# Reordering TensorE's filler matmuls, value rounds and sums in a fused attention kernel

### What is the reference?

```python
x = x + T[step] @ x
x = x + x @ W1[subject].T + b1[subject]
# attention: 16 heads of 32, queries from seq2, keys and values from x (and one self key per query)
q = (seq2 + b_self) @ Wq + bq
k = concat([x + b_prev, seq2 + b_self]) @ Wk + bk
v = concat([x, seq2]) @ Wv + bv
score_prev = einsum(q, k[:512]) / sqrt(32)        # masked beyond the item's length
score_self = sum(q * k[512:], -1) / sqrt(32)
weights = softmax(concat([score_prev, score_self], -1))
attn = weights[..., :-1] @ v[:512] + weights[..., -1:] * v[512:]
x = x + attn @ Wo + bo
x = x + x @ W3[cat] + b3[cat]
```

### What was edited?

The units' order becomes keys, queries, own values, self keys. The four value rounds of a group stand in two pairs. The self scores and the sums stand behind the last maximum tile, the first filler unit ahead of the first; the negated maxima are made once per group in place of once per tile. On ScalarE the reciprocal, the attended rows and the own values come ahead of the probability tiles; GpSimd's and VectorE's orders follow. T's first two blocks are loaded ahead of the last query fill.

```diff
 U_L1, U_L0 = 0, 6 * C
-U_Q, U_K, U_KSELF, U_VSELF, U_V = (4, 12, 16, 20), (5, 13, 17, 21), (6, 14, 18, 22), (11, 15, 19, 23), (7, 8, 9, 10)
+U_Q, U_K, U_KSELF, U_VSELF, U_V = (4, 13, 17, 21), (5, 12, 16, 20), (6, 15, 19, 23), (11, 14, 18, 22), (7, 8, 9, 10)
 U_FILL = 11
...
                 fill_k(i, 2)
-                fill(i, 3)
                 if not last:
...
                         load_t(i + 1, kc, xb_lo, C * (i + 1) + kc + 1)
+                fill(i, 3)
                 fill_k(i, 3)
...
                 chunk(U_Q[g], kc, lambda h: wq_s[:, h, kc, cols(g)], lambda h: ts_s[:, h, kc],
-                      ((x2_part, C * i + 3), (v_ready, C * i + 4), (prod_ready, G * i + 2), (prod_ready, G * i + 3))[g])
+                      ((x2_part, C * i + 3), (vself_ready, G * i + 1), (prod_ready, G * i + 2), (prod_ready, G * i + 3))[g])
...
                 chunk(U_K[g], kc, lambda h: wk_s[:, h, kc, cols(g)], lambda h: x2_s[:, h, kc],
-                      ((x2_part, C * i + 4), (vself_ready, G * i + 1), (vself_ready, G * i + 2), (vself_ready, G * i + 3))[g])
+                      ((x2_part, C * i + 4), (v_ready, C * i + 4), (vself_ready, G * i + 2), (vself_ready, G * i + 3))[g])
...
                     self_value(i, U_VSELF.index(unit), kc)
-                elif not last:
-                    l0(i + 1, unit - U_L0, kc, ((prod_ready, vself_ready)[(unit - U_L0) % 2], G * i + 4))
+                elif last:
+                    l2_out(i, last, kc % 2, kc // 2)
+                else:
+                    l0(i + 1, unit - U_L0, kc, ((vself_ready, prod_ready)[(unit - U_L0) % 2], G * i + 4))
...
                       (probs_ready, TILES * G * (i + 1)) if m >= 2 else
-                      ((prod_ready, vself_ready)[m], G * i + 4) if last else (x1_sum, C * (i + 1) + m + 3),
+                      ((vself_ready, prod_ready)[m], G * i + 4) if last else (x1_sum, C * (i + 1) + m + 3),
                       sc[m - 2][:, 0] if m >= 2 else None)
...
-                shares = (((1, 2, 1, 2, 1, 1, 1), 4, 2, 0, 1), ((1, 2, 1, 2, 1, 1, 0), 4, 2, 1, 1),
-                          ((1, 2, 1, 2, 1, 1, 0), 4, 2, 1, 1), ((1, 1, 1, 1, 0, 0, 0), 0, 0, 0, 0)) if last else (
-                          ((1, 2, 1, 2, 1, 1, 1), 5, 2, 1, 0), ((1, 2, 1, 2, 1, 1, 0), 4, 2, 1, 1),
-                          ((1, 2, 1, 1, 1, 2, 0), 4, 2, 1, 4), ((1, 2, 1, 2, 1, 1, 0), 4, 2, 1, 1))
+
+                usual = ((1, 1, 1, 1, 1, 1, 0), 2, 2, 2, (1, 1, 1, 1))
+                closing = ((0, 0, 0, 0, 0, 0, 0), 0, 0, 0, (1, 1, 1, 1))
+                shares = (usual, usual, usual, closing if last else usual)
+                beside_next(C)
                 for g in range(G):
-                    between, tail, behind, first, close = shares[g]
+                    between, tail, ahead, behind, within = shares[g]
                     max_tile(g, 0)
...
                         beside_next(between[t - 1])
-                        if t == 1:
-                            self_scores(g)
-                            if g:
-                                begin_sums(g - 1)
-                        if t == TILES - 1 and g:
-                            sums(g - 1)
+                        if t == 3 and g:
+                            begin_sums(g - 1)
                         max_tile(g, t)
                     beside_next(tail)
+                    if g:
+                        sums(g - 1)
+                    self_scores(g)
+                    beside_next(ahead)
                     transpose_rows(g)
...
                     prob_tile(g, 1)
-                    beside_next(first)
+                    beside_next(within[0])
                     prob_tile(g, 2)
+                    beside_next(within[1])
                     prob_tile(g, 3)
+                    prob_tile(g, 4)
+                    beside_next(within[2])
+                    prob_tile(g, 5)
                     weigh(g, 0)
-                    prob_tile(g, 4)
-                    prob_tile(g, 5)
                     weigh(g, 1)
                     prob_tile(g, 6)
+                    prob_tile(g, 7)
                     spread_self(g)
-                    prob_tile(g, 7)
+                    beside_next(within[3])
                     weigh(g, 2)
-                    beside_next(close)
                     weigh(g, 3)
...
                 for m in range(2):
-                    for kc in range(C - 1):
+                    for kc in range(2 if last else 0, C - 1):
                         l2_out(i, last, m, kc)
...
-            def project_q(i, g):
+            def project_q_hi(i, g):
                 if at_start(i) and g == 0:
...
                 act.wait_ge(gemm_ready, units(i) + U_Q[g] + 1)
-                wait(act, ss_ready, G * i + g)
                 wait_stacked(act, qst_in, q_filled, i, g)
...
                                ).then_inc(qhi_ready, 1)
+
+            def project_q(i, g):
+                wait(act, ss_ready, G * i + g)
                 act.activation(q_f[:, :], gb[U_Q[g] % 2][:, :], ACT.Identity, bias=bcol[:, BQ, g:g + 1], scale=SCALE
...
                             x2_keep(m - 1)
+                project_q_hi(i, 0)
                 project_q(i, 0)
...
+                self_values(i, 0)
+
                 for g in range(G):
                     if g < G - 1:
-                        self_values(i, g)
+                        project_k(i, g + 1)
+                        if g == 1 and not last:
+                            x_hi_block(i + 1, 0)
+                            x_hi_block(i + 1, 1)
+                        project_q_hi(i, g + 1)
+                    elif not last:
+                        x_hi_block(i + 1, 2)
+                        x1_next_block(i + 1, 0)
+                    if g:
+                        reciprocal(i, g - 1)
+                    self_weight(i, g)
+                    if g < G - 1:
                         project_q(i, g + 1)
...
                                 hi(at_s[:, 0, n], raw_shared(3, n), w_hi)
-                        if g == 1 and not last:
-                            x_hi_block(i + 1, 0)
-                            x_hi_block(i + 1, 1)
                     elif not last:
-                        x_hi_block(i + 1, 2)
-                        x1_next_block(i + 1, 0)
                         x_hi_block(i + 1, 3)
                     if g:
-                        reciprocal(i, g - 1)
-                    self_weight(i, g)
+                        attended(i, g - 1)
+                    spread_rows(i, g)
                     if g < G - 1:
-                        project_k(i, g + 1)
-                    spread_rows(i, g)
+                        self_values(i, g + 1)
                     for t in range(TILES):
                         prob_tile(i, g, t)
-                        if g and t == 1:
-                            attended(i, g - 1)
-                        if g == G - 1 and not last and t in (3, 5):
-                            x1_next_block(i + 1, 1 + t // 4)
-                    if g == 2:
-                        self_values(i, 3)
+                        if g == G - 1 and not last and t == 5:
+                            x1_next_block(i + 1, 1)
+                            x1_next_block(i + 1, 2)
                 reciprocal(i, G - 1)
...
                     group = G * i + g
-                    pool.wait_ge(probs_used, C * group + 2)
+                    if g == 1 and not last:
+                        pool.wait_ge(rows_in, (HG - 1) * (group + 1))
+                        x_lo_block(i + 1, 0)
+                        x_lo_block(i + 1, 1)
+                    if g == 2 and not last:
+                        pool.wait_ge(t_lo, C * (i + 2))
+                    pool.wait_ge(probs_used, C * group + 1)
+                    pool.wait_ge(probs_ready, TILES * group + 4)
                     add_probs(0, 1, pair_ready)
                     if g < G - 1:
-                        pool.wait_ge(probs_used, C * group + 4)
+                        pool.wait_ge(probs_used, C * group + 3)
+                        pool.wait_ge(probs_ready, TILES * group + 8)
                         add_probs(2, 3, rest_ready)
...
                             split_q(i, g + 2)
-                        if g == 1 and not last:
-                            x_lo_block(i + 1, 0)
-                            x_lo_block(i + 1, 1)
-                        elif g == 2 and not last:
+                        if g == 2 and not last:
                             x_lo_block(i + 1, 2)
...
                 group, c, h0 = G * i + g, t // 2, 2 * (t % 2)
-                n = TILES * group + t + 1
-                dve.wait_ge(m_ready, n)
-                wait(dve, negm_ready, n - TILES)
+                dve.wait_ge(m_ready, TILES * group + t + 1)
+                if t == 0:
+                    wait(dve, negm_ready, group)
                 dve.tensor_reduce(mx[:, c, h0:h0 + 2], sc[t % 2][:, :, :], AX.X, ALU.max).then_inc(red_ready, 1)
-                if t == 0:
```

(43 more changed lines are left out.)

### What does the profiler show before the change?

One profiled execution on the slowest core, in us unless ns is written; L12 is line 12 of the kernel. 1 busy time (PEld: TensorE's weight loads), 2 busy tenths in 40 slices (PEclk: granted clock), 3 DMA queues, 4 the chain that ended last, 5 costly groups with the idle time before them and its releaser, 6 DMA issues.

```text
span 1391.3 us, 18808 instructions
## 1 busy us (share of the span) xinstructions
PE 1345.9 (97%) x6368; PEld 897.5 (65%) x6368; DVE 791.6 (57%) x1243; ACT 583.7 (42%) x855; POOL 567.9 (41%) x240
## 2 busy tenths in 40 slices
PE   6999999999999999999999999999999999999988
PEld 5666568655785557756587565866658666586645
DVE  4376644666445665456654576546764467536653
ACT  4344542454325434254443544434443344523442
POOL 4145450455404644046340663316623265323532
PEclk9999999999999999999999999999999999999999
DMA  6565433653347522565236562363633537243440
GB/s 204 123 146 80 132 113 47 105 81 119 106 59 107 93 98 98 74 94 115 73 108 80 79 151 71 90 87 56 151 106 71 83 45 166 91 77 48 61 121 31
DMA packets 68889, 133.66 MB, mean 96 GB/s; under 512 B 10911, under 2 KB 11039, under 8 KB 66480
## 3 DMA queue, kind: packets, MB, share of 16 engines
q1 hardware_dynamic: 68856, 133.24, 46.6%
HBM read 72.34 MB, written 10.54 MB: 60 GB/s over the span
## 4 chain that ended last, share of the span: by engine, by line
PE 75%; DVE 10%; ACT 8%; issue 5%; POOL 2%; DMA 0%; SPq 0%; ACTq 0%; DVEq 0%
PE gb L407 16%; PE gb L408 15%; PE gb L409 15%; PE sc L564 7%; DVE mx L1089 7%; PE pv L620 7%; PE sc L580 6%; ACT probs L783 6%; PE ms L638 3%; PE pv L590 2%; PE sc L407 1%; ACT at_s L795 1%; PE sc L408 1%; PE sc L409 1%; POOL probs L945 1%
## 5 line engine op out<-in xcount | busy, mean ns | idle before, releaser
L945 POOL TENSOR_TENSOR probs<-probs 128x2048 f32<-128x2048 f32 x80 | 368.5, 4616 | 372.1 <-PE pv L620 370.3
L1089 DVE TENSOR_REDUCE mx<-sc 128x2 f32<-128x1024 f32 x256 | 313.5, 1224 | 132.7 <-PE sc L564 129.8
L783 ACT ACTIVATE probs<-sc 128x1024 f32<-128x1024 f32 x256 | 246.6, 1024 | 41.0 <-PE sc L580 41.0
L580 PE MATMUL sc<-qst,kst 101*128 101x512 f32 x512 | 173.7, 434 | 14.2 <-ACT probs L783 9.2
L564 PE MATMUL sc<-kst,qst 97*128 97x512 f32 x512 | 171.4, 416 | 1.2 <-DVE mx L1089 1.1
L580 PEld LDWEIGHTS sc<-qst,kst 101*128 101x128 f32 x512 | 82.8, 190 | 121.2 <-ACT probs L783 101.4
L942 POOL TENSOR_TENSOR q_lo<-q_f,q_hi 128x512 fp32r<-128x512 f32 x24 | 30.8, 1283 | 299.4 <-ACT q_f L737 299.1
L620 PE MATMUL pv<-probs,v_sb 128*32 128x512 f32 x1024 | 137.2, 608 | 2.8 <-ACT probs L783 2.8
L564 PEld LDWEIGHTS sc<-kst,qst 97*128 97x128 f32 x512 | 88.1, 188 | 68.8 <-issue 28.7
L929 POOL TENSOR_TENSOR qst<-raw,kst 128x512 fp32r<-128x512 f32 x32 | 41.7, 1323 | 119.3 <-ACT kst L727 119.3
L752 ACT ACTIVATE vself<-gb 128x512 f32<-128x512 f32 x32 | 19.1, 598 | 163.4 <-PE gb L409 163.4
(11 more groups left out here) (156 smaller groups left out, 2851.9 us busy)
## 6 DMA issues: line engine op xcount, KB each, us to landing
qst<-q_hi SPq DMA_DIRECT2D x64, 256.0 KB
kst<-k_hi SPq DMA_DIRECT2D x64, 256.0 KB
ts_s<-wo_parts SPq DMA_DIRECT2D x16, 1024.0 KB, 6.0
raw<-in_w_blk SPq DMA_DIRECT2D x36, 256.0 KB, 2.7
raw<-in_Tt SPq DMA_DIRECT2D x32, 256.0 KB, 5.4
qst<-q_lo SPq DMA_DIRECT2D x32, 256.0 KB
kst<-k_lo SPq DMA_DIRECT2D x32, 256.0 KB
out_t<-xres SPq DMA_DIRECT2D x32, 256.0 KB, 2.0
```

Of the source, the lines that this page charges most:

```text
L580: mm = pe.matmul(sc[t % 2][:, j], kst[0:K_ALL, slot, h0 + j, cols(c)], qst[0:K_ALL, slot, h0 + j, :], start=True, stop=True)
L783: act.activation(probs[:, t // 2, 2 * (t % 2):2 * (t % 2) + 2], sc[t % 2][:, :, :], ACT.Exp).then_inc(probs_ready, 1)
L945: pool.tensor_tensor(probs[:, c], probs[:, c], probs[:, other], ALU.add).then_inc(ready, 1)
L1089: dve.tensor_reduce(mx[:, c, h0:h0 + 2], sc[t % 2][:, :, :], AX.X, ALU.max).then_inc(red_ready, 1)
```

### How fast was the old version?

| | before |
|---|---|
| median of 3 runs | 1393.97 us (1392.8 to 1394.52) |
| the profiled execution's own time | 1393.15 us |
| its span in the trace | 1391.3 us |
| granted TensorE clock, mean | 0.998 of full speed |
| TensorE matmul busy | 1345.9 us (97%) |
| VectorE busy | 791.6 us (57%) |
| ScalarE busy | 583.7 us (42%) |
| GpSimd busy | 567.9 us (41%) |
| chain that ended last | PE 75%, DVE 10%, ACT 8%, issue 5%, POOL 2% |

### Faster or slower?

Faster: a run takes 1.3% less time than it did.

| | before | after |
|---|---|---|
| median | 1394.24 us (4 runs) | 1376.29 us (4 runs, 1375.69 to 1377.08) |
| ratio of the two, 95% interval | | 0.9874 (0.9856 to 0.9891) |
| span of the profiled execution | 1391.3 us | 1374.1 us |
| granted TensorE clock, mean | 0.998 | 0.995 |

A forecast was written before the change was run, and what follows sets the result against it. TensorE was taken to bound the kernel in 32 rounds of about 28 us: 1394 - 29 (blocks) - 7 (ScalarE) + 13 (VectorE waits) = 1371, stated as 1370 us, range 1353 to 1389 us.

The forecast's parts named there:

- The pairs and the sums: Value rounds paired and sums put ahead of self scores: 88 column-tiled blocks fewer at 0.33 us, 29 us saved.
- ScalarE's pace: Probability stage: attended rows' 0.69 us step moves ahead of tiles, four fillers between them; 0.3 us in 24 rounds, 7 us saved.
- The 0.33: One column-tiled fp32 matmul block less saves 0.13 + 0.20 us, the latter from the score tile behind it.
- The row that it cited: Profile row 2, cited for TensorE waiting for the next probability tile behind ScalarE's attended-rows step.
- VectorE needs 1.25 us for a maximum tile: Maximum stage: VectorE's period stays 0.08 us over TensorE's 1.17; five tiles, 32 rounds, 13 us of new waits.
- The chain through exponential, transposition and spreading: Behind the self scores, after the maxima are negated once: two plus two filler chunks (2.8 us) were expected to be just enough cover.
- the strongest way to the other side: Exponential, transposition and spreading not covered, reciprocal and attended rows now standing ahead: 1 us more wait per round, about 1402 us.

### Why was the prediction right, and where its steps were off?

The prediction was 1370 us (1353 to 1389), 24 us faster; measured were 1376.3 us, 17.9 us faster. Direction and range held. Of its terms one was 1.6 times too large, one eight times, one was far too small, one came near by another mechanism, and two losses were missing. The pairs and the sums had been put at 29 us and measured about 14; ScalarE's pace had been put at 7 us and measured about 25. These errors and the missing losses nearly cancel, so that the total came within 6 us is in part luck.

The main cause of the gain is the probability stage, the eight tiles of a group whose exponentials ScalarE takes. Before, ScalarE did eight exponentials and, between the second and third, the 0.69 us step of the attended rows of the last group, and TensorE waited for the next exponential. After, that step is done ahead, and four filler chunks (three matmuls of 512 columns each, work for the next group) stand among the tiles in place of two, so that TensorE alone sets the pace. At an equal number of fillers the stage is about 1.3 us shorter in groups 1 to 3. With that one step put back between the tiles the changed kernel took 1393.0 us, within 0.2% of the kernel before: in the finished arrangement its place decides over about 16 of the 18 us. It does not do so alone. With this step alone moved early, and VectorE's normalisation that it needs with it, the kernel before took 1387.8 us, 8 to 9 us less, of which the stage of group 1 shows 0.43 of the step's 0.69 us. That a lone value round had covered the rest is the likely reason.

Step by step:

- Forecast: one block of column-tiled fp32 matmuls less is worth 0.33 us; pairing the value rounds (the four blocks of a group in which the probabilities weigh the values) makes two fewer per group, 64 in all, 21 us. The mechanism is right, the size was not. With the pairs taken apart again the probability stage of the changed kernel grew by 0.42 us for two blocks, 0.21 us each: 13 us in 32 groups. Of these only 6 to 8 us reached the total (1383.9 us), as the other part fell into the wait for the keys' copies in group 0 and a wait behind the heads. The 0.33 took 0.20 us from the link of the tile behind the block in the chain of waits, 0.67 against 0.47 us; but the starts in the timeline move apart only by 0.10 us there (0.57 against 0.47 us). The rest of such a link hangs on an end that the profile models.
- Forecast: the sums (the denominators of the last group) put ahead of the self scores save another 24 blocks, 8 us. This failed. With a filler chunk moved between the two the last group of an item took at most 0.05 us more, so joining them is worth about 1 us. The self scores are not column-tiled (128 x 128 in the timeline, the sums 128 x 32), so there was no second block of the same kind to join. The self scores took 0.88 us before and 0.91 us behind the sums, and the step that opens the sums, which had followed the self scores, now stands alone and brings its own two gaps of 0.10 us. That this test kernel was 6 to 8 us slower in all is no support: in groups 1 and 2 it also made the next queries ready later, which held up the reciprocal behind them on ScalarE and made the transposition wait (4.7 us in place of 1.2 in all).
- Forecast: TensorE waits for ScalarE in the probability stage, 0.3 us in 24 groups, 7 us. Right in kind, and the most undersized term. The stage's 1.3 us less the 0.42 of the pairs leave about 0.85 us in each of 24 groups, and group 0, without attended rows, gained about 0.65 us through the fillers. The row that it cited shows a wait of 0.18 us. In a pipelined trace the loss is in the distances between starts (tiles 0.91 us apart that need 0.47 to 0.58), not in the idle time printed.
- Forecast: VectorE needs 1.25 us for a maximum tile and TensorE 1.17, so TensorE waits 0.08 us in five tiles of 32 groups, 13 us. The size came near, the mechanism failed. The tiles with one filler chunk start 1.17 us apart and wait for nothing, and VectorE's reductions start 1.13 us apart when their work is waiting. What was overlooked is the last tile, which has no filler ahead of it: it starts 0.78 us behind the one before in place of 0.47, with a printed wait of 0.15 us for VectorE. In the last group of an item the printed wait is 0.7 us, where VectorE also sums the next item's x. In all the stage is about 0.35 us longer at equal fillers, 11 us, so that the 13 us were near is luck.
- Forecast: the chain through exponential, transposition and spreading is just covered by two plus two chunks. It held: from the transposition to the first probability tile group 1 takes 1.78 us, against 1.71 before, and 0.1 to 0.2 us more in groups 1 and 2 are all it cost. So the strongest way to the other side, 1 us of wait more per group, did not come.
- Missing: the copies that stack the queries and keys. The low part of group 1's queries is now ready 3 us behind the self scores of group 0, and the keys' copies are issued behind its copy; they landed 1.4 us after TensorE was ready for group 1, in six items, 8.3 us. With the keys' copies issued first the kernel took 1366.6 us, 10 to 11 us faster than the change. The Trainium skill, "DMA: Bandwidth & Descriptors", section "Queues, rings and completion order", says that descriptors are consumed in ring order on each DMA engine. The trace fits that: a copy of 256 KB issued last of nine, with the DMA engines busy throughout, took 9.04 us to land.
- Also missing: in the last item's last group the maximum tiles stand without fillers, and TensorE's granted clock was at half (1.2 GHz) over about 14 us there, against 7 us before. Summed over stretches of 2 us that is up to 3.5 us of full-speed time more. It is an upper bound, as TensorE also idled in these stretches, and no run isolated it.

In sum the terms are 13 (pairs) + about 25 (ScalarE's pace and the fillers, eight groups at 0.65 and 24 at 0.85 us) + 4 (less wait ahead of transposition and tiles in groups 0 and 3) - 11 (maximum stage, the sums in it) - 8 (DMA) - 3.5 (clock) - 2 (the stages behind the heads) = 17.5 us against 17.9. Only the pairs, ScalarE's step and the DMA wait were isolated by runs; the others are read from the two traces, and the close match of the sum does not prove each of them.

That the parts need each other was shown by pairing the value rounds alone in the kernel before: 1428.4 us, 2.4% slower. Value rounds had stood where TensorE would else wait for an exponential. Taken out with no filler in their place they left waits of 0.18, 0.89 and 0.18 us one behind the other. This made each stage 0.53 us longer, and about as much again went with stretches at half clock.

### What carries over to other kernels?

Work that alternates with another engine's results is cover first and an expense second: before grouping it to save switches, put other work in its place, or the saving turns into waits. Read what a gap costs from the distances between starts with and without it, not from the length of one link of the chain. When a stretch of work gets shorter, look at every transfer that was hidden behind it, and at the order in which they are issued: a ready copy behind an unready one is late by the other's delay.

### What did the runs show of the hardware that was not expected?

- A block of column-tiled fp32 matmuls that stands by itself between other matmuls costs 0.21 us more, entering and leaving together, than the same block joined to another (two value rounds apart against paired: 0.42 us for two blocks more in the stage). In the chain a lone value round adds 0.99 us and a joined pair 1.85. The Trainium skill, "TensorEngine Tiling (Array Packing)", section "Key Properties", says that "changing tiling mode (not just tile) drains the TensorE". By that rule the price falls on each change of mode; the runs agree for the value rounds. The sums and the self scores are of two different tilings (128 x 32 and 128 x 128), and joining them saved at most 0.05 us, which fits the same rule. That the drain is the whole price is not shown: the value rounds also differ from their neighbours in type (fp32 beside fp32r), and no run separates the two.
- Short waits went together with a lower clock. In the kernel before with the value rounds paired and nothing else changed, three waits of 0.18, 0.89 and 0.18 us within 3 us were followed, in some groups and not in others, by a stretch at 1.2 GHz in place of 2.4 (granted clock 0.59 over 4 us), in which a pair of value rounds took 3.36 us in place of 1.92. The waits made each probability stage 0.53 us longer, 17 us over 32 groups; the span grew by 34 us, and the other 17 us go with the stretches at half clock. Why some groups fell to it and others, with the same waits, did not stays open.
